# Regroup transfers of a small vision tower: images 1 and 3 issued on ScalarE's queue instead of SyncE's

### What is the reference?

```
Q = x @ Wq.T + bq                     # x: (B, 65, 128), K and V alike
Q = Q.reshape(B * H, L, dh)           # H = 8 heads, dh = 16; no transpose
attn = softmax(einsum('bqd,bkd->bqk', Q, K) * dh ** -0.5)
context = einsum('bqk,bkd->bqd', attn, V).reshape(B, L, D)
out = context @ Wo.T + bo + x         # then LayerNorm, then
h_shared = swiglu(flat @ shared_in_w.T)      # shared expert, and 8 routed experts
```

### What was edited?

The two loops on SyncE over the four images now run over images 0 and 2. ScalarE issues the transfers of images 1 and 3 behind the same semaphores, at four places of its stream: half 0's Q, K and V before `qk_out(1)`, half 1's after it, half 0's context in the attention loop at unit 4 behind `unit_exp(6)`, half 1's context behind `context_out(1, 1)`.

```diff
+SP_IMAGES, ACT_IMAGES = (0, 2), (1, 3)
...
+        def regroup_qkv(eng, h, i):
+            eng.dma_start(qkv_c[32 * i:32 * i + DH, h].rearrange("d j c t -> d j (c t)"),
+                          qkv_f[:, h, i].rearrange("p c t -> p (c t)")).then_inc(s_qkvc[h][i], 16)
+
+        def regroup_context(eng, h, i):
+            eng.dma_start(ctx_f[:, h, i, :], ctx_c[32 * i:32 * i + DH, h]).then_inc(s_ctxf[h], 16)
...
-                for i in range(HI):
-                    sp.dma_start(qkv_c[32 * i:32 * i + DH, h].rearrange("d j c t -> d j (c t)"),
-                                 qkv_f[:, h, i].rearrange("p c t -> p (c t)")).then_inc(s_qkvc[h][i], 16)
+                for i in SP_IMAGES:
+                    regroup_qkv(sp, h, i)
             for h in range(HALVES):
                 sp.wait_ge(s_ctxc, 2 * (h + 1))
-                for i in range(HI):
-                    sp.dma_start(ctx_f[:, h, i, :], ctx_c[32 * i:32 * i + DH, h]).then_inc(s_ctxf[h], 16)
+                for i in SP_IMAGES:
+                    regroup_context(sp, h, i)
...
+            def act_regroup_qkv(h):
+                act.wait_ge(s_qk, 2 * (h + 1))
+                act.wait_ge(s_v, h + 1)
+                act.wait_ge(s_zero, 1)
+                for i in ACT_IMAGES:
+                    regroup_qkv(nc.scalar, h, i)
+
+            act_regroup_qkv(0)
             qk_out(1)
+            act_regroup_qkv(1)
...
+            def act_regroup_context(h):
+                act.wait_ge(s_ctxc, 2 * (h + 1))
+                for i in ACT_IMAGES:
+                    regroup_context(nc.scalar, h, i)
...
                 if n + 2 < ALL_UNITS:
                     unit_exp(n + 2)
+                if n == 4:
+                    act_regroup_context(0)
...
             context_out(1, 1)
+            act_regroup_context(1)
```

### What did one profiled run look like?

One profiled execution on the slowest core, in us unless ns is written; L12 is line 12 of the kernel. 1 busy time (PEld: TensorE's weight loads), 2 busy tenths in 40 slices (PEclk: granted clock), 3 DMA queues, 4 the chain that ended last, 5 costly groups with the idle time before them and its releaser, 6 DMA issues.

```text
span 109.0 us, 1548 instructions
## 1 busy us (share of the span) xinstructions
PE 90.2 (83%) x534; PEld 66.0 (61%) x534; DVE 62.6 (57%) x171; ACT 46.5 (43%) x103; POOL 18.8 (17%) x18
## 2 busy tenths in 40 slices
PE   5902998697629799599999995988999799899990
PEld 4602684385415688487889864854576576466670
DVE  1099757431235469556663305997636698788521
ACT  4060134555840676455733761755624144540000
POOL 8999402140054000000000000000032100000000
PEclk9995579999995999999999999999999999999999
DMA  0799800003690000000020003000000000000101
GB/s 18 207 379 355 341 0 0 0 0 83 111 99 0 0 6 3 0 0 6 11 41 0 6 0 49 0 0 0 0 0 0 6 0 0 3 0 11 37 0 49
DMA packets 4615, 4.97 MB, mean 46 GB/s; under 512 B 1792, under 2 KB 3712, under 8 KB 4480
## 3 DMA queue, kind: packets, MB, share of 16 engines
q1 hardware_dynamic: 4608, 4.88, 16.4%
HBM read 3.54 MB, written 0.27 MB: 35 GB/s over the span
## 4 chain that ended last, share of the span: by engine, by line
PE 59%; DVE 18%; DMA 7%; ACT 5%; issue 5%; SPq 2%; DVEq 0%
PE PS L1139 13%; PE PS L997 7%; PE PS L1018 5%; PE PS L939 5%; DMA qkv_c<-qkv_f 4%; PE PS L1093 4%; DMA eps_in<-eob 4%; PE PS L930 4%; PE PS L956 3%; PE PS L1007 3%; DVE fneg L563 3%; PE PS L1127 2%; PE PS L951 2%; SPq L335 2%; PE PS L1103 2%
## 5 line engine op out<-in xcount | busy, mean ns | idle before, releaser
L930 PE MATMUL PS<-zeros 128*128 128x256 f32 (+2 forms) x66 | 19.1, 404 | 1.2 <-DVE zeros L558 1.2
L1139 PE MATMUL PS<-hsc,weo_s 128*128 128x260 f32 x56 | 15.3, 401 | 0.0
L930 PEld LDWEIGHTS PS<-zeros 128*128 128x128 f32 x66 | 13.3, 216 | 3.2 <-DVE zeros L558 1.2
L997 PE MATMUL PS<-k_l,q_l 128*65 128x260 f32 x32 | 9.7, 437 | 4.1 <-ACT k_l L296 2.9
L825 DVE TENSOR_TENSOR hsc<-hid,PS 128x520 f32<-128x520 f32 x14 | 9.6, 692 | 5.2 <-PE PS L1127 2.9
L1139 PEld LDWEIGHTS PS<-hsc,weo_s 128*128 128x128 f32 x56 | 9.8, 189 | 2.9 <-issue 0.6
L660 DVE TENSOR_REDUCE mx<-PS 65x8 f32<-65x520 f32 x8 | 5.6, 696 | 9.2 <-PE PS L997 9.2
L377 POOL TENSOR_TENSOR hsp<-hid,cb_s 128x520 f32<-128x520 f32 x2 | 2.6, 1288 | 47.2 <-ACT cb_s L516 47.2
L939 PE MATMUL PS<-x_s,wn 128*128 128x256 f32 x16 | 6.2, 568 | 4.8 <-DVE wn L579 4.8
L449 ACT ACTIVATE prob<-prob 65x520 f32<-65x520 f32 x8 | 5.1, 637 | 9.5 <-DVE prob L665 9.5
L1018 PEld LDWEIGHTS PS<-v,probT 65*65 65x65 f32 x128 | 8.3, 139 | 0.9 <-ACT probT L463 0.9
(11 more groups left out here) (126 smaller groups left out, 145.4 us busy)
## 6 DMA issues: line engine op xcount, KB each, us to landing
weo_s<-weo SPq DMA_DIRECT2D x1, 1024.0 KB, 7.2
qkv_c<-qkv_f SPq DMA_DIRECT2D x8, 97.5 KB, 3.8
wtok_s<-wtok SPq DMA_DIRECT2D x2, 256.0 KB, 4.7
x_s<-patches SPq DMA_DIRECT2D x2, 256.0 KB, 4.9
win_s<-win SPq DMA_DIRECT2D x1, 512.0 KB, 5.3
ctx_f<-ctx_c SPq DMA_DIRECT2D x8, 32.5 KB, 2.1
out<-o_s SPq DMA_DIRECT2D x2, 130.0 KB, 1.7
wqkvo_s<-wqkvo SPq DMA_DIRECT2D x1, 256.0 KB, 4.7
```

Of the source, the lines that this page charges most:

```text
L930: mm(bank(b, n), zeros[:, 0:EMB], zeros[:, 0:n], start=True, stop=True)
L997: last = mm(scores(n)[:, g], q_h[:, chunk], k_h[:, :, chunk], start=True, stop=True)
L1139: last = mm(bank(y_bank(h), HT), weo_s[:, e, k], src[:, k], start=False, stop=(e == EXPERTS - 1 and k == NK - 1))
```

### How long did it take before?

| what | value |
|---|---|
| time, median of 2 runs (lowest, highest) | 122.34 us (121.78, 122.9) |
| the profiled execution's own time / its span | 110.83 us / 109.0 us |
| busy share of the span: TensorE, VectorE, ScalarE, GpSimd | 83%, 57%, 43%, 17% |
| chain that ended last: TensorE, VectorE, DMA, ScalarE, "issue", SyncE's queue | 59%, 18%, 7%, 5%, 5%, 2% |
| SyncE's time for one issue `qkv_c<-qkv_f`, min / median / max | 547 / 598 / 692 ns |
| SyncE's time for one issue `ctx_f<-ctx_c`, min / median / max | 544 / 600 / 615 ns |
| from issue to landing, median: `qkv_c`, `ctx_f` | 3.8 us, 2.1 us |
| TensorE's idle time before the first scores (line 997) | 2.9 us, after ScalarE's `k_l` |
| granted TensorE clock, 24.4 to 32.0 us / 32.0 to 33.5 us / 33.5 to 35.5 us | 1.00 / 0.60 / 0.50 |
| busy share of the 16 DMA engines, 29.1 to 32.0 us | 0.95 |

### What was predicted before the run?

ScalarE was taken to set the end around the regroup, with little slack among engines in attention and behind it. Plus 0.9, 0.85 and 1.05 us summed to plus 2.8 us: 125.1 us, range 122.6 to 127.1.

### What happened to the run time?

The kernel now needs 3.0% more time.

| | kernel before | changed kernel |
|---|---|---|
| time, median of all runs (lowest, highest) | 111.19 us (110.57, 122.9), 10 runs | 114.3 us (113.69, 125.83), 11 runs |
| ratio, undisturbed runs | 1 | 1.0302, 95% interval 1.0265 to 1.0338 |
| span of the trace that is read here | 109.0 us | 112.1 us |

The change costs 3.0%, some 3.3 us. Some executions of either kernel show a lower mean granted clock (0.82 to 0.89 instead of 0.93 to 0.97) and take some 11 us longer; ratios are of the others, called undisturbed here, and the 122.34 us in the table ahead is the median of two executions as long as the disturbed ones, while the trace beside it is of an undisturbed one. The trace of the changed kernel that is read here was taken with the first experiment, in an execution of 113.93 us.

The account below looks back on a forecast made before the run.

Parts of the forecast that it names:

- Direction and main mechanism: Whole kernel: pairs of issues on ScalarE delay work behind them; slower by over 2% was given chance 0.54.
- half 0's first pair is free: Ahead of `qk_out(1)`: half 0's Q, K, V pair falls into a gap of ScalarE and costs nothing.
- the way to the other side: An issue holds ScalarE far less than 0.6 us; time about 121.9 us, within 2%, an outcome given chance 0.41.
- The sum: Whole kernel: the costs, with at most 0.1 us from context landing earlier, come to plus 2.8 us, giving 125.1 us.
- Keys: Regroup: half 1's pair stands ahead of the key copies, which end near 32.6 us against 31.68: plus 0.9 us.
- Unit 5: Attention: half 0's context pair holds the `probT` copy from 53.88 to 55.0; 0.25 us slack leaves plus 0.85 us.
- LayerNorm: Behind attention: half 1's context pair holds the next LayerNorm's logarithm from 64.79 to about 65.85: plus 1.05 us.
- Clock: Gate logits: the pause ahead grows from 1.2 to over 2 us; clock could fall, 1 to 2 us more.
- Image 3 lands about 0.6 us earlier: Regroup: image 3's transfer lands about 0.6 us earlier, worth nothing because ScalarE is the later one.

Follow-up runs that it names:

- the first experiment: The changed kernel run once more with no edit, for a trace; undisturbed runs 113.93 and 114.33 us, ratio 1.029 to the kernel before.

### Why was the prediction right and where it was wrong?

**Main cause.** The change puts two transfer issues of ScalarE at a time ahead of work on the chain, and ScalarE runs in program order. A pair holds it 1.3 to 1.5 us. Ahead of the key copies this costs 1.22 us, in unit 5 of the attention 0.35 us, and ahead of the logarithm of the LayerNorm 1.25 us; in the traces 2.8 of the 3.1 us. The rest is TensorE's clock: 0.89 us more behind the pause that the late keys lengthen, 0.64 us less at the start, where nothing was changed. With three of the pairs left on ScalarE's queue but two of them moved behind that work, and half 0's context back on SyncE, the kernel took 110.5 to 110.9 us, ratio 0.998 (0.990 to 1.006). With all transfers on SyncE and a copy of about 1.3 us in ScalarE's stream, ahead of the key copies and ahead of the LayerNorm's logarithm, it was slower by 2.6% (2.1 to 3.1). So it is ScalarE's time at these places, not the queue.

**Direction and main mechanism: right.** It was forecast that three of the four pairs delay ScalarE ahead of work on the chain, that half 0's first pair is free, and that the way to the other side (issues that hold ScalarE far less than 0.6 us) is unlikely. The issues took 0.55 to 0.88 us. The sum was plus 2.8 us; undisturbed runs give 3.3. That the three pairs cost 2.8 us in the traces as well is in part luck: two terms were 0.5 us too small together and the third 0.5 us too large, as told below, and the clock was left out.

**The failed step: what the sum was added to.** The forecast of 125.1 us added 2.8 us to 122.34 us. That was the median of two executions, while the traced execution from which every term came had taken 110.83 us. An 11.5 us gap between these two numbers stood in one table and was not used. More runs of the kernel before have their median at 111.19 us, the changed one at 114.3, far below the range of 122.6 to 127.1. On the traced execution's own time the sum would have been 113.6 us. As a ratio the forecast was plus 2.3%, against 3.0% measured.

**Keys (forecast plus 0.9, measured plus 1.22).** Each issue of the pair ahead of the key copies was put at SyncE's 0.59 us. The first took 0.56, the second 0.88 us. With the gaps the pair was 0.2 us longer, and with a gap more to the first copy 0.3.

**Unit 5 (forecast plus 0.85, measured plus 0.35).** The pair that sends half 0's context was set to start when the exponential ends. It started with it (54.57 beside 54.56 us), as the copies it waits for had ended at 54.27 us: ScalarE's queue went on to the issue while the arithmetic ran. Only the second issue stood in the way of the `probT` copy, which came 0.6 us later; 0.25 us of that was slack of TensorE, as forecast.

**LayerNorm (forecast plus 1.05, measured plus 1.25).** The pair ahead of the logarithm has the same mis-sized second issue, 0.87 us. Here nothing overlaps, as the pair waits for ScalarE's own last copy.

**Clock (left out of the sum, named for another place).** The pause before the gate logits did grow, from 1.16 to 2.42 us, but in the trace of the changed kernel the clock stayed at 1.00 there. It cost before that: the pause before the scores grew from 2.9 to 4.1 us, and the stretch behind it took 6.37 instead of 5.48 us. This 0.89 us was missing from the sum. In the traces 0.64 us of it is offset near the start, in work that is the same in both kernels: there the single matmuls go from 634 to 379 ns at 15.2 us before and at 13.9 us in the changed kernel. A hold of ScalarE without transfers gave the same 6.38 us. With three more units of work on zeros ahead of the scores (pause 2.83 us) the clock never fell there. It then fell behind the gate logits' pause instead, the place that was named. What decides between the two places is open: one execution of the changed kernel with a lower clock in attention had the 4.1 us pause and only 5.16 us behind it.

**"Image 3 lands about 0.6 us earlier": wrong, and without effect.** All four images were there 6.20 us after the first issue in both kernels. In both, the transfers land one in some 0.95 us, while SyncE alone issues one in 0.64 us: earlier issues only made image 3's transfer take longer, 4.9 us instead of 4.1. What sets the 0.95 us is not shown; the 0.95 busy share of the 16 DMA engines between 29.1 and 32.0 us lies mostly behind this image's landing at 30.54 us, and between 24 and 29 us the share was 0.44.

### What carries over to other kernels?

An issue cost the engine that makes it over half a microsecond of its stream. In this kernel, moving issues from an engine with nothing else to do to one on the chain was a loss where they stood ahead of work, and neither loss nor gain where that engine idled. Whether there can be a gain is seen beforehand from two spacings: here the issues came every 0.64 us and the landings every 0.95 us, so the issues were not what was waited for. Before a sum is added to a time, check that time against the traced execution; where the two differ by more than the sum, forecast a difference or a ratio, or widen the range to hold both. And check a granted clock that the profile gives against the length of single matmuls: here it gave 1.00 over a stretch in which they lasted 634 ns, as at 0.50.

### What did the runs show of the hardware?

- The second of two issues in a row took ScalarE 0.86 to 0.88 us, the first 0.56, in the two places where SyncE issues its pair at the same time. In unit 5, where SyncE had begun 0.27 us before ScalarE, the pair took 1.29 us together, and 1.21 us in the kernel that issues it behind the key copies, when SyncE was done. That the simultaneous issues hinder each other fits this, but was not tried by itself.
- ScalarE can issue a transfer while its arithmetic runs, if the issue's semaphores are met: at 54.57 us beside an ACTIVATE of 54.56 to 55.20, and, with the issues behind the key copies, at 29.96 us beside a copy of 29.88 to 31.00.
- A pause of 2.83 us before the scores left TensorE's clock alone; pauses of 2.85 to 4.1 us there were followed by the lower level in the seven other traces. A pause of 2.42 us before the gate logits was followed by it in that same execution, one of 2.43 us with context alone on ScalarE was too, and one of 2.42 us in the changed kernel was not. The length of the pause alone does not tell. The Trainium skill, "TensorE: Matmul & The Clock Gate", section "What's actually happening", puts it that the throttled state is the default and activity releases it. That agrees with the low clock at the first scores and its return while TensorE is fully busy.
